# Experts' stage: the sixth hidden tile packed, and the down adapter's matmuls at another place of the step

## What was changed

The gate's last 64 columns move into the unused half of the up weights' sixth tile, so that one product puts up into rows 0 to 63 and gate into rows 64 to 127 of one bank; the readers take the gate from there. The sixth tile of a value to be multiplied down holds its high part in rows 0 to 63 and its low part in rows 64 to 127, with the weights twice, so that two passes stand for three. The down adapter works on tile c-3 between the up and the gate product of step c, where it worked on tile c-2 at the end of the step.

```diff
+FULL = HID // P
+LAST = HID - FULL * P
...
-             "wu": [((al, al, slice(0, HID)), d["w_up"])],
-             "wg": [((al, al, slice(0, HID)), d["w_gate2"])],
+            "wu": [((al, al, slice(0, HID)), d["w_up"]),
+                    ((al, al, slice(HID, HP)), d["w_gate2"][:, :, FULL * P:HID])],
+             "wg": [((al, al, al), d["w_gate2"][:, :, 0:FULL * P])],
...
+        def valid(h):
+            return slice(0, LAST if h % HT == FULL else P)
+        def gate_of(h):
+            h %= HT
+            return ps_u[h % 2][LAST:2 * LAST, :] if h == FULL else ps_g[h % 2][:]
...
+        def down_passes(pe, out, hi, lo, w_h, w_l, h, start, stop, swap):
+            full = slice(0, P)
+            terms = ([(hi, full, w_h), (hi, slice(0, LAST), w_l)] if h == FULL else
+                     [(hi, full, w_h), (lo, full, w_h), (hi, full, w_l)])
...
                         for h in range(HT):
-                            three_passes(pe, out, mix_h[:, h, tok], mix_l[:, h, tok],
-                                         wd_h[:, h, :], wd_l[:, h, :], h == 0, False)
+                            down_passes(pe, out, mix_h[:, h, tok], mix_l[:, h, tok],
+                                        wd_h[:, h, :], wd_l[:, h, :], h, h == 0, False, True)
...
+            def down_adapter(c, n, h):
+                hh = (h - 3) % HT
...
+                for r in range(2):
+                    pe.wait_ge(chl_done, 2 * (c - 3) + r + 1)
+                    last = down_passes(pe, ps_d[r][:], ch_h[r][hh % 2][:], ch_l[r][hh % 2][:],
+                                       da_h[:, hh, :], da_l[:, hh, :], hh, hh == 0, hh == HT - 1, False)
+                last.then_inc(da_done, 1)
...
                     j = h % 2
-                    for out, w_h, w_l, b_h, b_l, a, read in (
+                    if h == 1:
+                        at_least(pe, p1_done, c - 1)
+                    if h == FULL:
+                        at_least(pe, s1_done, c - 1)
+                        for kt in range(KT):
+                            three_passes(pe, ps_u[j][:], wu_h[:, kt, hid], wu_l[:, kt, hid],
+                                         x2h[k][:, kt, :], x2l[k][:, kt, :], kt == 0, False)
+                        down_adapter(c, n, h)
+                        pe.wait_ge(aml_done, 4 * n + 2)
+                        for b_h, b_l, a in ((bu_h, bu_l, 0), (bg_h, bg_l, 1)):
+                            last = three_passes(pe, ps_u[j][:], b_h[:, hid], b_l[:, hid],
+                                                am_h[k][:, a, :], am_l[k][:, a, :], False, a == 1)
+                    for out, w_h, w_l, b_h, b_l, a, read in () if h == FULL else (
                             (ps_u[j], wu_h, wu_l, bu_h, bu_l, 0, s1_done),
                             (ps_g[j], wg_h, wg_l, bg_h, bg_l, 1, p1_done)):
+                        if a == 1 and live(c - 3, STEPS):
+                            down_adapter(c, n, h)
                         at_least(pe, read, c - 1)
...
-                if live(c - 2, STEPS):
-                    hh = (h - 2) % HT
-                    nn = n if h >= 2 else n - 1
-                    if hh == 0:
-                        at_least(pe, zp_done, 2 * nn)
-                    for r in range(2):
-                        pe.wait_ge(chl_done, 2 * (c - 2) + r + 1)
-                        last = three_passes(pe, ps_d[r][:], da_h[:, hh, :], da_l[:, hh, :],
-                                            ch_h[r][hh % 2][:], ch_l[r][hh % 2][:], hh == 0, hh == HT - 1)
-                    last.then_inc(da_done, 1)
```

More of the change, by code:

```diff
@@ L1169, in _ @@
             v.tensor_scalar(soft[:], soft[:], inv[:, 0:1], None, ALU.mult).then_inc(soft_done, 1)
-EXPERT_WEIGHTS = (("au", [KT, P]), ("ag", [KT, P]), ("wu", [KT, HP]), ("wg", [KT, HP]), ("bu", [HP]), ("bg", [HP]),
+EXPERT_WEIGHTS = (("au", [KT, P]), ("ag", [KT, P]), ("wu", [KT, HP]), ("wg", [KT, FULL * P]), ("bu", [HP]), ("bg", [HP]),
                   ("da", [HT, P]), ("wd", [HT, DM]), ("db", [DM]))
@@ L1190, in by_tiles @@
     def by_tiles(src):
-        full = HID // P
-        return [((al, slice(0, full), al), src[0:full * P, :].rearrange("(t p) n -> p t n", p=P)),
-                ((slice(0, HID - full * P), full, al), src[full * P:HID, :])]
+        return [((al, slice(0, FULL), al), src[0:FULL * P, :].rearrange("(t p) n -> p t n", p=P)),
+                ((slice(0, LAST), FULL, al), src[FULL * P:HID, :]),
+                ((slice(LAST, 2 * LAST), FULL, al), src[FULL * P:HID, :])]
     loads = {"au": [((al, al, al), d["up_a"])],
              "ag": [((al, al, al), d["gate_a"])],
-             "wu": [((al, al, slice(0, HID)), d["w_up"])],
-             "wg": [((al, al, slice(0, HID)), d["w_gate2"])],
+            "wu": [((al, al, slice(0, HID)), d["w_up"]),
+                    ((al, al, slice(HID, HP)), d["w_gate2"][:, :, FULL * P:HID])],
+             "wg": [((al, al, al), d["w_gate2"][:, :, 0:FULL * P])],
              "bu": [((al, slice(0, HID)), d["up_b"])],
-             "bg": [((al, slice(0, HID)), d["gate_b"])],
+             "bg": [((al, slice(0, FULL * P)), d["gate_b"][:, 0:FULL * P]),
+                    ((al, slice(HID, HP)), d["gate_b"][:, FULL * P:HID])],
              "da": by_tiles(d["down_a"]),
@@ L1261, in mix_slot, with low_of @@
             return (HT * k + h) % 4
+        def valid(h):
[3 more added lines that the diff above has]
+            return ps_u[h % 2][LAST:2 * LAST, :] if h == FULL else ps_g[h % 2][:]
+        def low_of(hi, lo, h):
+            return (hi, slice(LAST, 2 * LAST)) if h % HT == FULL else (lo, slice(0, P))
+        def down_passes(pe, out, hi, lo, w_h, w_l, h, start, stop, swap):
+            full = slice(0, P)
+            terms = ([(hi, full, w_h), (hi, slice(0, LAST), w_l)] if h == FULL else
+                     [(hi, full, w_h), (lo, full, w_h), (hi, full, w_l)])
+            for m, (x, rows, w) in enumerate(terms):
+                a, b = (x[rows], w[rows]) if swap else (w[rows], x[rows])
+                last = pe.matmul(out, a, b, start=start and m == 0, stop=stop and m == len(terms) - 1)
+            return last
         def walk(eng, step):
@@ L1348, in output @@
                         for h in range(HT):
-                            three_passes(pe, out, mix_h[:, h, tok], mix_l[:, h, tok],
-                                         wd_h[:, h, :], wd_l[:, h, :], h == 0, False)
+                            down_passes(pe, out, mix_h[:, h, tok], mix_l[:, h, tok],
+                                        wd_h[:, h, :], wd_l[:, h, :], h, h == 0, False, True)
                         last = three_passes(pe, out, z_h[:, tok], z_l[:, tok], db_h[:], db_l[:], False, True)
                     last.then_inc(fin_done, 1)
+            def down_adapter(c, n, h):
+                hh = (h - 3) % HT
+                nn = n if h >= 3 else n - 1
+                if hh == 0:
+                    at_least(pe, zp_done, 2 * nn)
+                for r in range(2):
[3 more added lines that the diff above has]
+                last.then_inc(da_done, 1)
             def step(n, h, k):
@@ L1377, in step @@
                     last.then_inc(ug0_done, 1)
+                if not live(c, STEPS) and live(c - 3, STEPS):
+                    down_adapter(c, n, h)
                 if live(c - 1, STEPS):
@@ L1384, in step @@
                     pe.wait_ge(aml_done, 4 * (nn + 1))
-                    for out, b_h, b_l, a in ((ps_u[hh % 2], bu_h, bu_l, 2), (ps_g[hh % 2], bg_h, bg_l, 3)):
+                    gate = ps_u[hh % 2] if hh == FULL else ps_g[hh % 2]
+                    for out, b_h, b_l, a in ((ps_u[hh % 2], bu_h, bu_l, 2), (gate, bg_h, bg_l, 3)):
                         last = three_passes(pe, out[:], b_h[:, prev], b_l[:, prev],
-                                            am_h[kk][:, a, :], am_l[kk][:, a, :], False, True, True)
+                                            am_h[kk][:, a, :], am_l[kk][:, a, :], False, out is not gate or a == 3,
+                                            True)
                     last.then_inc(ug1_done, 1)
-                if live(c - 2, STEPS):
-                    hh = (h - 2) % HT
-                    nn = n if h >= 2 else n - 1
-                    if hh == 0:
-                        at_least(pe, zp_done, 2 * nn)
-                    for r in range(2):
-                        pe.wait_ge(chl_done, 2 * (c - 2) + r + 1)
-                        last = three_passes(pe, ps_d[r][:], da_h[:, hh, :], da_l[:, hh, :],
-                                            ch_h[r][hh % 2][:], ch_l[r][hh % 2][:], hh == 0, hh == HT - 1)
-                    last.then_inc(da_done, 1)
             a_x(0, 0)
@@ L1420, in step @@
                         at_least(act, da_done, c - 3)
-                        act.activation(ch_h[r][j][:], ch_f[r][j][:], ACT.Copy).then_inc(chh_done, 1)
+                        on = valid(h - 2)
+                        act.activation(ch_h[r][j][on], ch_f[r][j][on], ACT.Copy).then_inc(chh_done, 1)
```

(28 more changed lines are left out.)

## The program it belongs to

```
# after a mixer layer: xt is (4096, 256); 8 experts, the top 2 by a router; rank 16 adapters
base_up, base_gate = xt @ w_up.T, xt @ w_gate.T            # hidden width 704 = 5 * 128 + 64
for e in range(8):
    c = weight of expert e for each token (0 where it is not chosen)
    lo_up   = 2.0 * (xt @ up_A[e].T   @ up_B[e].T)
    lo_gate = 2.0 * (xt @ gate_A[e].T @ gate_B[e].T)
    ch = c[:, None] * silu(base_up + lo_up) * (base_gate + lo_gate)
    mixed_h   += ch
    lora_down += 2.0 * (ch @ down_A[e].T @ down_B[e].T)
out = mixed_h @ w_down.T + lora_down
```

## Baseline

| what | before |
|---|---|
| median of 3 runs (lowest to highest) | 2096.7 us (2096.28 to 2098.9) |
| profiled execution: its own time / its span | 2095.5 / 2093.7 us |
| whole span, TensorE busy | 1940.1 us (93%) |
| whole span, VectorE / GpSimd / ScalarE busy | 1433.7 / 1222.5 / 1044.2 us |
| granted TensorE clock, mean of the span | 0.962 |
| 1820 to 1880 us, in the experts' stage: TensorE / VectorE / GpSimd / ScalarE busy | 59.14 / 35.54 / 33.92 / 20.16 us |

### One profiled run, no edit

One profiled execution on the slowest core, in us unless ns is written; L12 is line 12 of the kernel. 1 busy time (PEld: TensorE's weight loads), 2 busy tenths in 40 slices (PEclk: granted clock), 3 DMA queues, 4 the chain that ended last, 5 costly groups with the idle time before them and its releaser, 6 DMA issues. The chain is left out here.

```text
span 2093.7 us, 33452 instructions
## 1 busy us (share of the span) xinstructions
PE 1940.1 (93%) x11814; PEld 1723.0 (82%) x11814; DVE 1433.7 (68%) x2212; ACT 1044.2 (50%) x1625; POOL 1222.5 (58%) x1730
## 2 busy tenths in 40 slices
PE   3774999999999999999999999998996899999997
PEld 3763989999899899998999999988784688888886
DVE  6895677777767767767768677777457456666663
ACT  3664555555555555555555555555434333333331
POOL 2553666666666666666666666664434455555552
PEclk9886999999999999999999999999997899999998
DMA  3336234333343443433432443440746322112200
GB/s 103 123 128 174 64 81 85 87 82 74 89 81 68 94 81 67 95 81 68 95 81 66 96 82 64 76 83 16 192 140 233 105 61 61 54 55 57 56 21 21
DMA packets 137985, 180.22 MB, mean 86 GB/s; under 512 B 43216, under 2 KB 83312, under 8 KB 137840
## 3 DMA queue, kind: packets, MB, share of 16 engines
q1 hardware_dynamic: 137840, 178.34, 34.3%
HBM read 135.54 MB, written 42.76 MB: 85 GB/s over the span
## 5 line engine op out<-in xcount | busy, mean ns | idle before, releaser
L601 POOL TENSOR_SCALAR mix_dec<-mix_cum,c_cumT 128x256 f32<-128x256 f32 (+1 forms) x1024 | 428.3, 438 | 404.6 <-DVE mix_ps_c L733 396.4
L733 DVE TENSOR_TENSOR mix_ps_c<-mix_ps_c,mix_dec 128x384 f32<-128x384 f32 x512 | 290.0, 567 | 335.3 <-PE mix_ps_c L73 321.5
L694 ACT ACTIVATE mix_bc<-mix_ps_p 128x1024 fp32r<-128x1024 f32 x256 | 263.2, 1028 | 431.4 <-PE mix_ps_p L73 431.4
L71 PE MATMUL mix_ps_p<-m_xh,mix_w_h 128*128 128x512 f32 x1024 | 412.6, 403 | 10.7 <-DVE mix_w_l L710 10.7
L72 PE MATMUL mix_ps_p<-m_xl,mix_w_h 128*128 128x512 f32 x1024 | 400.3, 391 | 0.0
L73 PE MATMUL mix_ps_p<-m_xh,mix_w_l 128*128 128x512 f32 x1024 | 399.8, 390 | 0.0
L607 POOL TENSOR_TENSOR mix_dec<-mix_dec,mix_mask 128x512 f32<-128x512 f32 x256 | 330.7, 1292 | 21.3
L738 DVE TENSOR_TENSOR mix_bc<-mix_ps_p,mix_bc 128x1024 fp32r<-128x1024 f32 x256 | 311.0, 1215 | 3.7 <-ACT mix_bc L694 3.7
L703 ACT ACTIVATE mix_m_h<-mix_ps_c 128x384 fp32r<-128x384 f32 x512 | 250.9, 492 | 117.1 <-DVE mix_ps_c L733 100.5
L71 PE MATMUL mix_ps_c<-mix_bc 128*128 128x256 f32 (+1 forms) x1024 | 283.9, 277 | 3.9 <-DVE mix_m_l L746 3.9
L72 PE MATMUL mix_ps_c<-mix_bc 128*128 128x256 f32 (+1 forms) x1024 | 286.1, 279 | 0.0
(11 more groups left out here) (238 smaller groups left out, 3791.0 us busy)
## 6 DMA issues: line engine op xcount, KB each, us to landing
mix_cum<-cum_scratch SPq DMA_DIRECT2D x64, 1024.0 KB, 9.1
vT_scratch<-e_vs SPq DMA_DIRECT2D x16, 512.0 KB, 3.0
val_scratch<-e_vtok SPq DMA_DIRECT2D x16, 512.0 KB, 2.7
mix_w_raw<-w_bc SPq DMA_DIRECT2D x32, 256.0 KB, 4.0
mix_vst<-val_scratch SPq DMA_DIRECT2D x128, 64.0 KB, 8.3
mix_vT<-vT_scratch SPq DMA_DIRECT2D x64, 128.0 KB, 2.8
y_scratch<-mix_yst SPq DMA_DIRECT2D x64, 128.0 KB, 2.4
out_yb<-y_scratch SPq DMA_DIRECT2D x64, 128.0 KB, 2.9
```

The costliest lines, as they stand in the source:

```text
L71: pe.matmul(out, wh, xh, start=start, stop=False, skip_group_check=skip)
L601: last = pool.tensor_scalar(dec[t % 3][:, s, c * SEQ:c * SEQ + w], cum[i % 3][:, j, s * SEQ + c * P:(s + 1) * SEQ], ncumT[:, tile, g * GH ...
L694: act.activation(bc[t % 2][:, 0, :, :], ps_p[t % 2][:], ACT.Copy).then_inc(bh_done, 1)
L733: v.tensor_tensor(ps_c[:, s, 0:LW], ps_c[:, s, 0:LW], dec[(t - 1) % 3][:, s, :], ALU.mult).then_inc(mt_done, 1)
```

## Expected

The experts' stage was taken to go at the pace of TensorE's matmul stream plus short stalls; 16 + 18 us of new stalls less 3 and 18 gave 13, cut to 11: 2108 us, range 2098 to 2117.

## Timing with the edit

The edit cost 1.6% of the run time.

The change made the kernel slower: 2131.8 us median of 4 runs (2127.26 to 2133.72) against 2097.8 us before (4 runs), ratio 1.0156, 95% interval 1.0142 to 1.0171, or 34 us.

What follows compares the result with a forecast made beforehand.

Steps and rivals of the forecast that it cites:

- the move of the down adapter: Experts' stage, starts of steps 0, 2 and 3: TensorE waits uncovered for ScalarE's Silu, 0.9 us, 1.0 with refill; 3 us per block.
- Step 1: Start of step 1: the up product waits for VectorE to free the packed gate's bank, about 2.1 us against 0.5 before.
- The stall forecast to vanish: Experts' stage: TensorE's stall on the adapter's accumulator goes, about 0.4 us, counted seven times.
- its 2 us for other stalls: Experts' stage: some other stalls shrink as the side engines gain slack, lowering the sum from 13 to 11 us.
- 18 us off the stream: TensorE's matmul stream, experts' stage: eight removed matmuls at 0.227 us and four half-width at half, over eight blocks.
- The rival named in the prediction: ScalarE and VectorE answer sooner, about half the stalls show, 18 us saved wins: 2092 us; faster by over 0.2% given 0.14.

## Looking back

### Why the prediction was wrong

The direction was right and the size was not: forecast 2108 us, 11 over before, with a range of 2098 to 2117; measured 2131.8, 34 over.

**The main cause of the slowdown was forecast: the move of the down adapter.** Its six matmuls stood between the second experts' products and the next up product, and a Silu of 0.60 us on ScalarE, which that product waits for, ran beneath them. Moved, they leave TensorE idle for 0.85 us, and 0.13 more are lost as the first products behind the stall start further apart (the refill), at the start of steps 0, 2 and 3: 2.94 us per block, forecast 3. Moved alone in the kernel before, with no packing, the adapter made it 20 us slower (2117.2 against 2097.2); put back in the changed kernel, it took 27 us off (2105.0 against 2131.8).

**Step 1 was forecast too.** There the up product reuses the bank that holds the packed gate, and waits for VectorE. Forecast were 2.1 us where 0.5 was lost before; measured are 2.14 and 0.14 of refill, where 0.57 was lost. Most of it comes from the packed gate and not from the missing cover: with the adapter put back, a wait of 1.76 us remained. The stall forecast to vanish, 0.47 us before the adapter of step 2, did; so did 0.48 before the output, which the forecast had only in its 2 us for other stalls.

**The step that failed is the first term: "18 us off the stream".** It priced each matmul left out at a full pitch (the time from one start to the next), eight of 0.227 us and four of half that, 2.3 us per block, as if those that stay kept theirs. Only the six gate products came off, 1.36 us. The four adapter passes of the packed tile took 1.60 us and 0.11 in the restart behind them, 0.35 more than the six before; and the output took 11.09 us in place of 10.15. The sum is 1.36 - 0.35 - 0.94 = 0.07 us per block, about half a microsecond in all. The reason is the second pass over 64 rows in a stream of 128-row passes: its weights, and those of the pass behind it, were not loaded ahead, and the pitch went to 0.43 us. With that pass over all 128 rows the pitch was 0.227 again and the block 1.9 us shorter; it took 12 us off the changed kernel (2120.0 against 2131.8), and 16 off it with the adapter put back (2088.9 against 2105.0). The Trainium skill, page "TensorEngine Tiling (Array Packing)", section "Key Properties", says that changing the tiling mode, not just the tile, drains TensorE. The trace, which marks these passes 64*128 among others marked 128*128, agrees as far as the pitch goes, 0.43 us against 0.227; a drain itself is not shown in it.

**A term was missing: the clock.** The prediction counted matmuls at full clock throughout. In four of six full blocks TensorE's granted clock fell to half (1.2 in place of 2.4 GHz) shortly behind the stall of step 1, to 0.54 over one such stretch of 3.75 us, and those blocks took 1.65 us more, 1.1 per block on average. The Trainium skill, page "TensorE: Matmul & The Clock Gate", section "HAM oscillation — how this bites in real kernels", describes an engine that waits for a DMA between bursts of matmuls, longer than any stall here, and begins the next burst at half clock. The trace agrees in part: the clock fell only behind the stalls of 2.1 to 2.2 us and not behind each, and 0.2 to 1.3 us into the products that follow, not at their start. Behind stalls of 0.85 us (the move alone) and of 1.76 us (the adapter put back) no such stretch came in full blocks.

**The whole sum, per full block**, from one block of each kernel, with the half clock as the mean of six: Silu stalls 2.94, step 1 1.71, half clock 1.10, packed adapter 0.35, output 0.94, gate products -1.36, stalls that went -0.95: 4.73 us, measured 4.75. Against the forecast, the packing's saving that did not come is 2.2 us per block, 18 in eight, and the clock about 8: with them the forecast's 11 becomes 37, near the 34 of the medians and the 38 of the two profiled executions.

**The rival named in the prediction**, that half of the stalls would hide as ScalarE and VectorE answer sooner, did not happen. The Silu that opens steps 0, 2 and 3 was not held up by a queue: ScalarE was idle for 0.62 us before it, and for 0.63 in the kernel before. At step 1 VectorE did have a queue, and it was no shorter: the product that frees the bank ended 10.1 us after the last product of step 5 began, where VectorE's second product ended 9.9 us after it in the kernel before. But a part of the saving that the rival counted on exists: with the adapter put back and the second pass of the packed tile over all 128 rows, the packing made the kernel faster than before, 2088.9 us (ratio 0.9967, 0.9954 to 0.9981).

### What to carry to other kernels

Before a group of matmuls is moved, ask what runs beneath it: if the next product waits for a read of the bank just written, the group is the cover of that hand-over, and without cover its price is the way to the reader, the reader's duration and the way back (0.42, 0.60 and 0.05 us here), less the pitch of one product. A pass left out is worth its pitch only if the passes that stay keep theirs; here half a tile was better run over all 128 rows than as a 64-row pass in a stream of 128-row ones, by 12 and 16 us in two kernels. And where two tiles are packed in one bank, the bank comes free with the later of their readers: the wait at step 1 was 1.76 us with the packed gate and the adapter in its old place, against 0.44 before.

### What the runs showed of the hardware that was not expected

- A 64-row float32 pass of 512 columns between 128-row ones had a pitch of 0.43 us, against 0.227 for one of 128 rows: its weight load, and the next one's, began with their own matmuls. With 256 columns a quarter of the output took 2.77 us against 2.40 with 128 rows only.
- Stalls of TensorE of 2.14 to 2.24 us, once per block, were followed in four of six blocks by stretches at half the granted clock; stalls of 1.71 to 1.86 us at the same place were not. The length of the stall alone does not decide: of those of 2.14 to 2.15 us two were followed by such a stretch and two were not. What decides was not tried.
